# Causal masks of an attention round: one GpSimd instruction for four heads, placed between two butterflies

## The chip, the cores and the metric

The kernel runs on one core of a Trainium2 chip. The metric is the device time of one launch in microseconds (us), the median of several executions.

## The reference

One transformer block for a batch of 4, with 512 tokens of width 512 each. The attention has 16 heads of 32 channels. Its mask is applied after the softmax, so a masked weight is set to zero and the row isn't normalised again:

```python
h = _layernorm(x, axis=-1) * (1 + ca) + sa
q, k, v = ...                                     # h @ W + b, 16 heads of 32, rope on q and k
attn = jnp.einsum('bhqd,bhkd->bhqk', q, k) * scale
attn = jax.nn.softmax(attn, axis=-1)
tril = jnp.tril(jnp.ones((Tl, Tl), dtype=attn.dtype))
attn = attn * tril[None, None, :, :]
out = jnp.einsum('bhqk,bhkd->bhqd', attn, v)
x = x + ga * (out @ Wo + bo)
h = _layernorm(x, axis=-1) * (1 + cb) + sb
# FFN of 2048 channels: Hadamard transform, up and gate, silu(gate) * up, Hadamard transform, down
x = x + gb * ffn(h)
```

## The kernel before

The attention takes 16 blocks (m): 4 batches times 4 groups of 4 heads. A block has 4 rounds (q), one for each 128 query tokens. In a round TensorE makes the scores of four heads, VectorE their row maxima, ScalarE their exponentials, TensorE transposes the weights one round later, ScalarE copies them into `probs_t`, and GpSimd zeroes the masked half of each head's diagonal 128x128 tile. The sums over the values of a block are taken in two pairs of query tiles, in rounds 0 and 1 of the next block (`sums`), once their masks are done. In between TensorE works on the projections of later blocks. GpSimd also has one step of the rotary embedding in each round, and in most rounds of the first twelve blocks two pieces (128x512) of a butterfly on the down weight of the FFN, which is stored to memory for later. Then a projection stage and the FFN follow, each engine taking its instructions in program order.

Of the kernel before, what the change touches and what calls it, by code (L numbers as in the profile page):

```python
# [26 lines left out]
P = 128  # L27
# [3 lines left out]
NT = T // P  # L31
# [3 lines left out]
HG = P // HS  # L35
G = NH // HG
U = HG * NT
# [15 lines left out]
def wait_apart(engine, passed, *waits):  # L53


    for semaphore, value in waits:
        engine.wait_ge(semaphore, value)
    engine.sem_inc(passed, 1)
# [83 lines left out]
def x_home(t, b):  # L142

    return (t["tile_b"][:], t["arena"][:, 2 * NT:3 * NT, :], t["tile_a"][:], t["arena"][:, 3 * NT:4 * NT, :])[b]
# [8 lines left out]
def stage_attention(nc, a, sem, bank, t):  # L153
# [7 lines left out]
    with ctx:  # L161
        def sb(name, shape, dt=F32):
            return ctx.enter_context(nc.sbuf_tensor(name, shape, dt))
# [16 lines left out]
        probs = sb("probs", [P, HG, T])  # L180

        probs_t = [sb(f"probs_t{pair}", [P, HG, 2 * (pair + 1), 2 * P]) for pair in range(2)]
# [33 lines left out]
        s = {n: sem("b_" + n) for n in names.split()}  # L216
# [14 lines left out]
        M = B * G  # L231
# [20 lines left out]
        FLY_AT = {}  # L252
# [18 lines left out]
        def qk_freed(kind, m):  # L271

            return 2 * m + "qk".index(kind) + 1
# [31 lines left out]
        def turned(*use):  # L305

            return TURN[use] + 1
# [103 lines left out]
        def _(pe):  # L411
# [100 lines left out]
            def sums(m, pair):  # L512

                end = 2 * pair + 1
                if pair == 0 and m:
                    pe.wait_ge(s["vo_free"], m)
                pe.wait_ge(s["v_free"], (m // G + 1) * NT)
                pe.wait_ge(s["masked"], m * U + 2 * (pair + 1) * HG)
                for j in range(end + 1):
                    skip = P if j == end else 0  # L520
                    for h in range(HG):
                        hs = slice(h * HS, (h + 1) * HS)
                        ins = nc.tensor.matmul(vo[hs, 2 * pair * P + skip:2 * (pair + 1) * P], v_sb[:, m // G % 2, j, m % G * P + h * HS:m % G * P + (h + 1) * HS],
                                               probs_t[pair][:, h, j, skip:2 * P], start=j == 0, stop=j == end)
                ins.then_inc(s["av_done"], 1)
# [37 lines left out]
            for m in range(M):  # L563
                b, g = divmod(m, G)
                for q in range(NT):
                    u0 = m * U + q * HG
# [5 lines left out]
                    if q == 0 and m:  # L572
                        sums(m - 1, 0)
# [3 lines left out]
                    if work:  # L577
                        kind, i, lo, hi = work[0]
# [8 lines left out]
                    if q == 1 and m:  # L587
                        sums(m - 1, 1)
                        inv_transposes(m - 1)
# [446 lines left out]
        @block.gpsimd  # L1036
        def _(pool):

            for at, name in ((R_BO, "L0_attn_bo"), (R_WUG, "L0_ffn_Wscale_ug"), (R_SUU, "L0_ffn_SU_ug"),
                             (R_SUD, "L0_ffn_SU_dp")):  # L1040
                src = a[name].rearrange("(r p) -> r p", p=P)
                pool.dma_start(rows[at:at + src.shape[0], :], src).then_inc(s["scale_rows_loaded"], 16)

            def power(b):

                pool.wait_ge(s["vareps_done"], b + 1)
                nc.gpsimd.tensor_tensor(rstd[:], var_eps[:], t["neg_half"][:], ALU.pow).then_inc(s["rstd_done"], 1)

            def rope_cos(m, which):
                pool.wait_ge(s["qk_free"], qk_freed("qk"[which], m))  # L1050
                if m >= 2:
                    pool.wait_ge(s["sc_done"], (m - 1) * NT)
                nc.gpsimd.tensor_tensor(qk_rot[:, m % 2, which, :], qk_raw[:, which, :], rope[0][:],
                                        ALU.mult).then_inc(s["cos_done"], 1)

            def rope_add(m, which):
                pool.wait_ge(s["sin_done"], 2 * m + which + 1)
                pool.wait_ge(s["cos_done"], 2 * m + which + 1)
                nc.gpsimd.tensor_tensor(qk_rot[:, m % 2, which, :], qk_rot[:, m % 2, which, :], qk_swap[:, which, :],
                                        ALU.add).then_inc(s["rotated"], 1)  # L1060

            def split_wo_lo(kb):
                pool.wait_ge(s["wo_hi_done"], kb + 1)
                nc.gpsimd.tensor_tensor(wo_lo[:, kb, :], wo_raw[:, kb, :], wo_hi[:, kb, :].bitcast(F32),
                                        ALU.subtract).then_inc(s["wo_split"], 1)

            def split_ot_lo(b, kb):
                pool.wait_ge(s[f"ot_hi_done{b}"], kb + 1)
                hi, lo = ot_parts[b]
                raw = ot_raw[b][:, kb, :] if b < B - 1 else attn_out[:, kb % 2, :]  # L1070
                nc.gpsimd.tensor_tensor(lo[:, kb, :], raw, hi[:, kb, :].bitcast(F32),
                                        ALU.subtract).then_inc(s[f"ot_split{b}"], 1)

            def add_bias(i):


                pool.wait_ge(s[f"x{i // NT}_loaded"], 16)
                if i == 0:
                    pool.wait_ge(s["gab_loaded"], 16 * 2)
                x = x_home(t, i // NT)[:, i % NT, :]  # L1080
                nc.gpsimd.tensor_tensor(x, x, gab[:, 2 * (i // NT) + 1, :], ALU.add).then_inc(s["x_ready"], 1)

            def mask(uu):

                u = uu % U
                q, h = u // HG, u % HG
                wait_apart(pool, s["pool_passed"], (s["turn_free"], turned("probs", uu) + 2))
                v = probs_t[q // 2][:, h, q, q % 2 * P:(q % 2 + 1) * P]
                nc.gpsimd.affine_select(out=v, in_=v, compare_op=ALU.is_ge, fill=0.0, base=0,  # L1089
                                        pattern=[[1, P]], channel_multiplier=-1).then_inc(s["masked"], 1)  # L1090

            def fly(b, i):

                level, (half, op) = i // FLY_PIECES, divmod(i % FLY_PIECES, 2)
                if level == 0:
                    pool.wait_ge(s["wd_loaded"], (b + 1) * 16)
                else:
                    pool.wait_ge(s["butterfly"], b * FLIES + level * FLY_PIECES)
                n = P << level
                v, w = (wdn[:, (level + k) % 2, :].rearrange("p (m a n) -> p m a n", a=2, n=n) for k in range(2))  # L1100
                m = INTER // (2 * n)
                ms, ns = ((slice(half * m // 2, (half + 1) * m // 2), slice(0, n)) if m > 1
                          else (slice(0, 1), slice(half * n // 2, (half + 1) * n // 2)))
                nc.gpsimd.tensor_tensor(w[:, ms, op, ns], v[:, ms, 0, ns], v[:, ms, 1, ns],  # L1104
                                        (ALU.add, ALU.subtract)[op]).then_inc(s["butterfly"], 1)

            pool.wait_ge(s["c_zero"], 1)
            power(0)
            pool.wait_ge(s["tables_loaded"], 16 * 2)
            for which in range(2):  # L1110
                rope_cos(0, which)
                if which == 0:
                    rope_add(0, which)

            for m in range(M):
                b, g = divmod(m, G)
                for q in range(NT):
                    u0 = m * U + q * HG
                    if (m, q) == (0, 1):
                        power(1)  # L1120
                    if b < B - 2 and (g, q) == (2, 2):
                        power(b + 2)
                    if u0:
                        mask(u0 - 4)
                        mask(u0 - 3)
                    if m < M - 1:
                        (rope_cos, rope_add)[q % 2](m + 1, q // 2)
                    if u0:
                        mask(u0 - 2)
                        mask(u0 - 1)  # L1130
                    if (m, q) in FLY_AT:
                        k, pieces = FLY_AT[m, q]
                        for i in pieces:
                            fly(k, i)
                    for kb in POOL_WO.get((m, q), ()):
                        split_wo_lo(kb)
                    for of, kb in POOL_OT.get((m, q), ()):
                        split_ot_lo(of, kb)
                    for i in POOL_X.get((m, q), ()):
                        add_bias(i)  # L1140
            for h in range(HG):
                mask(M * U - HG + h)
            split_ot_lo(3, 2)
            for kb in range(KB):
                split_ot_lo(2, kb)
# [719 lines left out]
```

## Time and profile before

| | before |
|---|---|
| device time, median of 3 | 1028.18 us (1027.68 to 1033.32) |
| the profiled execution, its own time | 1031.31 us |
| its span | 1029.5 us |
| PE busy | 972.5 us (94%) |
| PE weight loads busy | 731.5 us (71%) |
| DVE busy | 681.7 us (66%) |
| ACT busy | 431.2 us (42%) |
| POOL busy | 336.6 us (33%) |
| from 200 to 250 us, in the attention: PE, DVE, ACT, POOL busy | 46.44, 43.45, 41.09, 43.22 us of 50 |

PE is TensorE, PEld its weight loads, DVE VectorE, ACT ScalarE, POOL GpSimd, SP the engine that issues most transfers. L12 is line 12 of the kernel. The page's 40 slices (each 25.7 us, the digit is the busy share in tenths) show the attention in the first 16:

```text
PE   4899989999999999876899999999999999999998
DVE  5788787798787796876445555545545455545788
ACT  4388888888888886355211111111111111111100
POOL 1479588587797767653200000000000000000000
PEclk9899999999999999887999999999999999999999
```

PEclk is the granted TensorE clock in tenths of full speed.

### The profile page before, as it was taken

How to read it: one execution, taken by the hardware profiler on the slowest of the kernel's cores; microseconds unless marked ns; L12 is line 12 of the kernel's file. 1: busy time of each engine (PE TensorE's matmuls, PEld its weight loads, DVE VectorE, ACT ScalarE, POOL GpSimd, SP SyncE). 2: the span in 40 equal slices, each digit the busy share in tenths (PEclk: the TensorE clock that was granted, in tenths of full speed). 3: DMA queues.
4: the chain of work that ended last, by engine and by line, in shares of the span. 5: the costliest groups of instructions: out<-in, count | busy, mean ns of one | idle time of the engine just before them, and what ended most of it. 6: DMA issues, size and time to landing. Idle time of an engine off the chain costs nothing.

```text
span 1029.5 us, 15026 instructions
## 1 busy us (share of the span) xinstructions
PE 972.5 (94%) x5337; PEld 731.5 (71%) x5337; DVE 681.7 (66%) x1115; ACT 431.2 (42%) x1026; POOL 336.6 (33%) x443
## 2 busy tenths in 40 slices
PE   4899989999999999876899999999999999999998
PEld 2666666566666666654688888888888888888886
DVE  5788787798787796876445555545545455545788
ACT  4388888888888886355211111111111111111100
POOL 1479588587797767653200000000000000000000
PEclk9899999999999999887999999999999999999999
DMA  9102400502202601510521120210302102100242
GB/s 336 69 1 93 133 12 22 198 30 77 68 12 94 215 2 63 203 43 1 122 41 21 27 35 1 42 21 3 55 4 41 21 1 41 21 1 1 82 133 92
DMA packets 109482, 63.84 MB, mean 62 GB/s; under 512 B 89224, under 2 KB 90060, under 8 KB 107872
## 3 DMA queue, kind: packets, MB, share of 16 engines
q1 hardware_dynamic: 106592, 56.56, 19.5%
q10 hardware_dynamic: 2688, 6.29, 1.6%
q8 instruction: 43, 0.70, 0.3%
q14 instruction: 31, 0.25, 0.1%
q0 software_dynamic: 128, 0.03, 0.0%
HBM read 47.11 MB, written 15.75 MB: 61 GB/s over the span
## 4 chain that ended last, share of the span: by engine, by line
PE 50%; DVE 1%; issue 0%; DVEq 0%
PE bank L1676 34%; PE bank L1694 16%; PE bank L1162 1%; DVE gab L1792 1%; DVE arena L1796 0%; DVE act_f L1748 0%; DVE pair_x_hi L1754 0%; DVEq L1795 0%; DVE pair_x_lo L1756 0%; DVEq L1736 0%; DVEq L1746 0%
## 5 line engine op out<-in xcount | busy, mean ns | idle before, releaser
L1723 ACT ACTIVATE act_f<-bank,ffn_scale 128x512 f32<-128x512 f32 x64 | 44.1, 689 | 400.6 <-PE bank L1676 400.6
L931 DVE TENSOR_REDUCE neg_max<-bank 128x1 f32<-128x512 f32 x256 | 158.8, 682 | 53.4 <-PE bank L508 53.2
L690 ACT ACTIVATE probs<-bank,neg_max 128x512 f32<-128x512 f32 x256 | 174.7, 698 | 15.7 <-DVE neg_max L931 15.1
L1748 DVE SCALAR_TENSOR_TENSOR act_f<-bank,ffn_scale,act_f 128x512 f32<-128x512 f32 x64 | 48.0, 750 | 181.0 <-PE bank L1676 180.9
L671 ACT ACTIVATE probs_t<-bank 128x128 f32<-128x128 f32 (+3 forms) x256 | 106.4, 445 | 45.6 <-PE bank L532 45.4
L532 PEld LDWEIGHTS bank<-ident,probs 128*128 128x128 f32 x640 | 74.6, 141 | 69.3 <-issue 54.2
L532 PE MATMUL bank<-ident,probs 128*128 128x128 f32 x640 | 106.5, 281 | 4.2 <-ACT ht_f L641 2.4
L1089 POOL TENSOR_SCALAR_AFFINE_SELECT probs_t<-probs_t 128x128 f32<-128x128 f32 x256 | 82.2, 332 | 79.4 <-ACT probs_t L671 77.7
L1767 DVE TENSOR_TENSOR arena<-bank,arena 128x512 f32<-128x512 f32 x112 | 77.2, 690 | 40.5 <-PE bank L1694 37.4
L1676 PE MATMUL bank<-h_hi,wug_hi 128*128 128x512 f32 x256 | 100.4, 392 | 1.8 <-DVEq L1736 1.8
L1676 PE MATMUL bank<-h_lo,wug_hi 128*128 128x512 f32 x256 | 100.2, 392 | 0.0
L1676 PE MATMUL bank<-h_hi,wug_lo 128*128 128x512 f32 x256 | 100.2, 391 | 0.0
L1694 PE MATMUL bank<-wdn_hi,pair_x_hi 128*128 128x512 f32 x256 | 99.6, 389 | 0.0
L1694 PE MATMUL bank<-wdn_hi,pair_x_lo 128*128 128x512 f32 x256 | 99.6, 389 | 0.0
L1676 PE MATMUL bank<-h_hi,pair_w_hi 128*128 128x512 f32 x256 | 99.6, 389 | 0.0
L1676 PE MATMUL bank<-h_lo,pair_w_hi 128*128 128x512 f32 x256 | 99.6, 389 | 0.0
L1676 PE MATMUL bank<-h_hi,pair_w_lo 128*128 128x512 f32 x256 | 99.6, 389 | 0.0
L1694 PE MATMUL bank<-wdn_lo,pair_x_hi 128*128 128x512 f32 x256 | 99.6, 389 | 0.0
L1104 POOL TENSOR_TENSOR wdn<-wdn 128x512 f32<-128x512 f32 x64 | 90.7, 1426 | 1.8 <-DMA wdn<-in_L_ffn_W_down 0.9
L508 PE MATMUL bank<-qk_rot 32*128 32x512 f32 x512 | 73.1, 640 | 14.4 <-ACT probs L690 10.5
L1676 PEld LDWEIGHTS bank<-h_hi,wug_hi 128*128 128x128 f32 x256 | 48.3, 189 | 12.3 <-DVEq L1736 2.2
L1676 PEld LDWEIGHTS bank<-h_hi,wug_lo 128*128 128x128 f32 x256 | 48.5, 189 | 10.2
(229 smaller groups left out, 1796.3 us busy)
## 6 DMA issues: line engine op xcount, KB each, us to landing
tile_a<-in_L_attn_x SPq DMA_DIRECT2D x4, 1024.0 KB, 6.6
wdn<-in_L_ffn_W_down SPq DMA_DIRECT2D x4, 1024.0 KB, 4.9
tile_b<-in_L_wmod SPq DMA_DIRECT2D x4, 1024.0 KB, 6.7
wd_d<-wdn SPq DMA_DIRECT2D x4, 1024.0 KB, 9.0
raw_ug<-in_L_ffn_W_up SPq DMA_DIRECT2D x28, 128.0 KB, 3.0
raw_ug<-in_L_ffn_W_gate SPq DMA_DIRECT2D x28, 128.0 KB, 3.1
raw_dn<-wd_d SPq DMA_DIRECT2D x56, 64.0 KB, 2.3
attn_d<-attn_out SPq DMA_DIRECT2D x12, 256.0 KB, 2.0
```

The costliest lines, as they stand in the source:

```text
L508: ins = nc.tensor.matmul(s_bank[h][:], qk_rot[hs, m % 2, 0, q * P:(q + 1) * P], qk_rot[hs, m % 2, 1, :], start=True, stop=True)
L532: ins = nc.tensor.transpose(out[:, j * P:(j + 1) * P], probs[:, uu % HG, j * P:(j + 1) * P], t["ident"][:])
L671: nc.scalar.activation(probs_t[q // 2][:, h, 0:q + 1, q % 2 * P:(q % 2 + 1) * P], turn_bank[TURN["probs", uu] % 2][:, 0:(q + 1) * P].rearr ...
L690: nc.scalar.activation(probs[:, u % HG, :], s_bank[u % HG][:], ACT.Exp, bias=neg_max[:, m % 2, u:u + 1], accum_out=row_sum[:, m % 2, u:u + ...
L931: nc.vector.tensor_reduce(neg_max[:, m % 2, u:u + 1], s_bank[h][:], AX.X, ALU.max, negate=True).then_inc(s["neg_max_done"], 1)
L1089: nc.gpsimd.affine_select(out=v, in_=v, compare_op=ALU.is_ge, fill=0.0, base=0, pattern=[[1, P]], channel_multiplier=-1).then_inc(s["maske ...
L1104: nc.gpsimd.tensor_tensor(w[:, ms, op, ns], v[:, ms, 0, ns], v[:, ms, 1, ns], (ALU.add, ALU.subtract)[op]).then_inc(s["butterfly"], 1)
L1676: ins = nc.tensor.matmul(bk[ib % 2][:], w[:, which, kb, ib * P:(ib + 1) * P], h[:, kb, b * T:(b + 1) * T], start=kb == 0 and n == 0, stop= ...
L1694: ins = nc.tensor.matmul(y_bank[(n_ * NT + tt) % YB][:], x[:, half, ib, ts], w[:, ib, :], start=ib == 0 and n == 0, stop=ib == EB - 1 and ...
L1723: nc.scalar.activation(act_f[:, ib % 2, :], g_bank[ib % 2][:], ACT.Silu, scale=fs[:, 1, e * EB + ib:e * EB + ib + 1]).then_inc(s["silu_don ...
L1748: nc.vector.scalar_tensor_tensor(out=f, in0=u_bank[ib % 2][:], scalar=fs[:, 0, e * EB + ib:e * EB + ib + 1], in1=f, op0=ALU.mult, op1=ALU. ...
L1767: nc.vector.tensor_tensor(acc[:, at, :], y_bank[i % YB][:], acc[:, at, :], ALU.add).then_inc(s["acc_done"], 1)
```

## The change

GpSimd now has one mask instruction for all four heads of a round, 64 instead of 256 in all. It waits until the last head's copy is done and stands behind the rotary step and the first butterfly piece of the round, ahead of the second piece; before, two masks stood ahead of the rotary step and two behind it. TensorE's wait for the masks counts rounds instead of heads.

```diff
--- before.py
+++ after.py
@@ -515,7 +515,7 @@
                 if pair == 0 and m:
                     pe.wait_ge(s["vo_free"], m)
                 pe.wait_ge(s["v_free"], (m // G + 1) * NT)
-                pe.wait_ge(s["masked"], m * U + 2 * (pair + 1) * HG)
+                pe.wait_ge(s["masked"], m * NT + 2 * (pair + 1))
                 for j in range(end + 1):
                     skip = P if j == end else 0
                     for h in range(HG):
@@ -1080,14 +1080,13 @@
                 x = x_home(t, i // NT)[:, i % NT, :]
                 nc.gpsimd.tensor_tensor(x, x, gab[:, 2 * (i // NT) + 1, :], ALU.add).then_inc(s["x_ready"], 1)
 
-            def mask(uu):
-
-                u = uu % U
-                q, h = u // HG, u % HG
-                wait_apart(pool, s["pool_passed"], (s["turn_free"], turned("probs", uu) + 2))
-                v = probs_t[q // 2][:, h, q, q % 2 * P:(q % 2 + 1) * P]
+            def mask(m, q):
+
+                last = m * U + (q + 1) * HG - 1
+                wait_apart(pool, s["pool_passed"], (s["turn_free"], turned("probs", last) + 2))
+                v = probs_t[q // 2][:, :, q, q % 2 * P:(q % 2 + 1) * P]
                 nc.gpsimd.affine_select(out=v, in_=v, compare_op=ALU.is_ge, fill=0.0, base=0,
-                                        pattern=[[1, P]], channel_multiplier=-1).then_inc(s["masked"], 1)
+                                        pattern=[[0, HG], [1, P]], channel_multiplier=-1).then_inc(s["masked"], 1)
 
             def fly(b, i):
 
@@ -1120,26 +1119,22 @@
                         power(1)
                     if b < B - 2 and (g, q) == (2, 2):
                         power(b + 2)
-                    if u0:
-                        mask(u0 - 4)
-                        mask(u0 - 3)
                     if m < M - 1:
                         (rope_cos, rope_add)[q % 2](m + 1, q // 2)
+                    k, pieces = FLY_AT.get((m, q), (0, ()))
+                    for i in pieces[:1]:
+                        fly(k, i)
                     if u0:
-                        mask(u0 - 2)
-                        mask(u0 - 1)
-                    if (m, q) in FLY_AT:
-                        k, pieces = FLY_AT[m, q]
-                        for i in pieces:
-                            fly(k, i)
+                        mask(*divmod(m * NT + q - 1, NT))
+                    for i in pieces[1:]:
+                        fly(k, i)
                     for kb in POOL_WO.get((m, q), ()):
                         split_wo_lo(kb)
                     for of, kb in POOL_OT.get((m, q), ()):
                         split_ot_lo(of, kb)
                     for i in POOL_X.get((m, q), ()):
                         add_bias(i)
-            for h in range(HG):
-                mask(M * U - HG + h)
+            mask(M - 1, NT - 1)
             split_ot_lo(3, 2)
             for kb in range(KB):
                 split_ot_lo(2, kb)
```

## Rows read from the trace of the kernel before

**Rows 1.** Waits of TensorE from 40 to 450 us: waiter, releaser: us, times, longest.

```profile
PE bank L508 <- ACT probs L690: 10.5, 35, 0.8
```

**Rows 2.** Groups of GpSimd by line: count | busy us, mean ns | idle before, releaser.

```profile
L1104 POOL TENSOR_TENSOR wdn<-wdn 128x512 f32<-128x512 f32 x64 | 90.7, 1426 | 1.8 <-DMA wdn<-in_L_ffn_W_down 0.9
L1089 POOL TENSOR_SCALAR_AFFINE_SELECT probs_t<-probs_t 128x128 f32<-128x128 f32 x256 | 82.2, 332 | 79.4 <-ACT probs_t L671 77.7 <-issue 0.4
```

**Rows 3.** Timeline from 200 to 212 us: start, duration, instructions [idle before, releaser].

```profile
205.95 1.29 POOL L1053 TENSOR_TENSOR qk_rot<-qk_raw,rope_cos 128x512 f32<-128x512 f32 x1
...
208.01 0.29 POOL L1089 TENSOR_SCALAR_AFFINE_SELECT probs_t<-probs_t 128x128 f32<-128x128 f32 x1 [0.52 <-ACT probs_t L671]
...
208.27 2.96 POOL L1104 TENSOR_TENSOR wdn<-wdn 128x512 f32<-128x512 f32 x2
...
208.48 1.61 DVE L785 TENSOR_TENSOR qk_swap<-qk_swap,rope_sin 128x512 f32<-128x512 f32 x1
...
211.37 0.59 PEld L523 LDWEIGHTS bank<-probs_t,arena 128*32 128x32 f32 x16 [0.29 <-issue]
```

## The prediction

> The change acts in the attention, where TensorE is busy nearly all the time and its only frequent wait is for the exponentials, 10.5 us in total; it never waits for a mask or for a rotary step of GpSimd [rows 1]. So GpSimd isn't what sets the end.
>
> What goes: 256 masks of 332 ns mean, 82.2 us busy, with 79.4 us of idle time before them [rows 2]. What comes: 64 masks of four heads. I have no row of that shape. Its bounds are 332 ns (only the fixed part counts) and four times that, 1.33 us, so GpSimd's busy time falls by between 61 and 0 us. None of it is on the path.
>
> What moves: the rotary product and the first butterfly piece no longer wait for two masks, and the mask is done later. In the block shown, the last head's mask ends at 208.30 and the sums that need it load weights at 211.37, 3.1 us later [rows 3]. The first butterfly piece (1.43 us, [rows 2]) can run in the idle time before the last copy, so the one long mask would end near 209.3, or 210.1 if the butterfly piece is in the way: still ahead of the sums. The second piece ends within the same round as before. The sum on the path is 0 us.
>
> A side effect: in the block shown VectorE's rotary product beside the two butterfly pieces took 1.61 us [rows 3]. With GpSimd's work moved, such overlaps shift and some maxima come earlier or later; that can touch only the 10.5 us of waits for exponentials [rows 1], so I give it some 2 us either way, with a slight lean to faster.
>
> The strongest way to slower: the long mask and the piece ahead of it delay the sums in each of the 16 blocks by 0.5 us, or push VectorE's work, and the time is 1036 us.
>
> I predict 1027.5 us, with a range of 1023 to 1031.5 us. Chances: faster by over 0.5% 0.10, within 0.5% 0.83, slower by over 0.5% 0.07.

## The result, and the profile after

The kernel became slower by half a per cent.

| | before | after |
|---|---|---|
| device time, median of 20 | 1027.97 us | 1033.49 us |
| lowest to highest | 1025.78 to 1033.32 us | 1031.72 to 1034.49 us |
| ratio after / before | | 1.0049, 95% interval 1.0040 to 1.0058 |
| span of the profiled execution | 1029.5 us | 1030.4 us |
| PE, DVE, ACT, POOL busy | 972.5, 681.7, 431.2, 336.6 us | 965.0, 693.8, 430.7, 304.0 us |

The two spans differ by less than the medians, because the page of before is of an execution that took 1031.31 us, more than its median, and the page of after of one that took 1032.18 us, less than its median. The granted TensorE clock of before was 0.87 and 0.82 from 400 to 450 and from 450 to 500 us, against 0.97 and 0.89 in the page of after. So the two traces are best compared inside the attention, up to some 390 us, where the granted clock was 1.00 in both but for 0.97 of both from 40 to 60 us. From 390 to 395 us before had 0.79 and after 1.00.

GpSimd's busy time fell by 32.6 us. VectorE's rose by 12.1 us with the same 1115 instructions. The two costliest groups of GpSimd in the trace of after (instructions, shapes, count | busy us, mean ns | idle before, releaser) answer to [rows 2]:

```profile
L1103 POOL TENSOR_TENSOR wdn<-wdn 128x512 f32<-128x512 f32 x64 | 89.7, 1402 | 1.7 <-DMA wdn<-in_L_ffn_W_down 1.7
L1088 POOL TENSOR_SCALAR_AFFINE_SELECT probs_t<-probs_t 128x512 f32<-128x512 f32 x64 | 45.3, 709 | 68.1 <-ACT probs_t L671 67.3
```

The merged mask took 709 ns, and all masks 45.3 us where they took 82.2 us. The waits of TensorE from 40 to 450 us, after (waiter, releaser: us, times, longest):

```profile
PE bank L508 <- ACT probs L690: 11.3, 35, 0.8
...
PE bank L532 <- ACT probs_t L671: 4.1, 7, 1.3
PE bank L532 <- ACT ht_f L641: 3.0, 2, 1.6
...
PE bank L480 <- DVE tile_a L761: 1.3, 1, 1.3
```

and the answers to them before, beside [rows 1]:

```profile
PE bank L532 <- ACT ht_f L641: 2.4, 2, 1.3
PE bank L532 <- ACT probs_t L671: 1.8, 4, 0.8
```

Still no wait for a mask: L523, the sums, isn't in either list. But the four waits shown sum to 19.7 us after and 14.7 us before (10.5 + 2.4 + 1.8; L480 has none in the list of before), 5.0 us more. By the starts of the scores in the two traces, after is behind before by 1.45 us at block 0 round 2, 2.31 us at block 1 round 0, 3.63 us at block 1 round 3, 4.1 us at block 5, 4.9 us at block 9 and 5.2 us at blocks 11 to 14. The 5.2 us is nearly the whole difference of the medians (5.5 us), and it comes in a few rounds, not in all 64. At the end of the attention it is 4.2 us, because this execution of before then lost 1.6 us in the stretch with the lower clock, which after didn't have.

The timeline of after from 211 to 217 us is the place of [rows 3], 4 us later:

```profile
211.99 0.64 POOL L1088 TENSOR_SCALAR_AFFINE_SELECT probs_t<-probs_t 128x512 f32<-128x512 f32 x1 [0.96 <-ACT probs_t L671]
212.32 0.86 DVE L785 TENSOR_TENSOR qk_swap<-qk_swap,rope_sin 128x512 f32<-128x512 f32 x1
212.60 1.70 POOL L1103 TENSOR_TENSOR wdn<-wdn 128x512 f32<-128x512 f32 x1
...
215.34 1.45 PEld L523 LDWEIGHTS bank<-probs_t,arena 128*32 128x32 f32 x32 [0.29 <-issue]
```

The mask ends at 212.63 and the sums begin at 215.34, 2.7 us later. So the path that the prediction looked at was indeed free.

What grew in the main is VectorE's work on SBUF tiles. In round 1 of block 0 VectorE normalises the next batch (L761), and TensorE waits to transpose it (L480). Before, from 50 to 55 us (start us, duration us, instructions):

```profile
50.39 1.91 DVE L761 TENSOR_SCALAR tile_a<-tile_a,mean_var,rstd 128x512 f32<-128x512 f32 x4
...
54.37 0.29 POOL L1089 TENSOR_SCALAR_AFFINE_SELECT probs_t<-probs_t 128x128 f32<-128x128 f32 x1 [4.89 <-ACT probs_t L671]
```

After, from 49 to 54.7 us:

```profile
49.81 1.31 POOL L1053 TENSOR_TENSOR qk_rot<-qk_raw,rope_cos 128x512 f32<-128x512 f32 x1
50.39 3.36 DVE L761 TENSOR_SCALAR tile_a<-tile_a,mean_var,rstd 128x512 f32<-128x512 f32 x4
51.06 1.48 POOL L1103 TENSOR_TENSOR wdn<-wdn 128x512 f32<-128x512 f32 x1
...
53.80 0.66 PE L480 MATMUL bank<-ident,tile_a 128*128 128x128 f32 x4 [1.34 <-DVE tile_a L761]
```

Before, GpSimd had sat 4.89 us in the wait of a mask while VectorE normalised. After, it ran a rotary step and a butterfly piece there, the four instructions took 3.36 instead of 1.91 us, and TensorE waited 1.34 us.

Of VectorE's instructions from 40 us to the end of the attention, four groups that take all their tensors from SBUF grew: the normalisations L761 (12 instructions) from 7.8 to 9.9 us, the casts L771 (12) from 7.5 to 8.2, the splits L773 (12) from 11.2 to 14.7, the accumulations L822 (4) from 5.0 to 5.2. These 40 together went from 31.5 to 38.0 us. The largest such group went the other way: the rotary products L785 (30) fell from 32.2 to 29.8 us. With them the 70 instructions took 63.7 us before and 67.8 us after. The 254 row maxima, which read PSUM, took 157.6 us in both. The Trainium skill, page "SBUF — State Buffer", section "Who interferes with whom", says that VectorE's copies, casts and tensor_scalar operations in their two-port modes, and its operations with two SBUF inputs beside a GpSimd instruction that reads SBUF, contend with GpSimd for a shared pair of ports, and that the second to come is blocked for the whole instruction of the first. The traces agree in this: the groups whose time changed are of these kinds.

### The profile page after: what moved, and what is told of

It reads as the page before. It is cut to its first block, busy times and chain, and to the rows that moved or that the text cites. A ratio compares the mean times of both kernels' runs of the same rounds, so it can differ in the third digit from the quotient of the medians.

```text
span 1030.4 us, 14642 instructions
## 1 busy us (share of the span) xinstructions
PE 965.0 (94%) x5337; PEld 724.9 (70%) x5337; DVE 693.8 (67%) x1115; ACT 430.7 (42%) x1026; POOL 304.0 (30%) x251
## 4 chain that ended last, share of the span: by engine, by line
PE 50%; DVE 1%; issue 0%; DVEq 0%
PE bank L1671 34%; PE bank L1689 16%; PE bank L1157 1%; DVE gab L1787 1%; DVE arena L1791 0%; DVE act_f L1743 0%; DVE pair_x_hi L1749 0%; DVEq L1790 0%; DVE pair_x_lo L1751 0%; DVEq L1731 0%; DVEq L1741 0%
## 5 line engine op out<-in xcount | busy, mean ns | idle before, releaser
L1088 POOL TENSOR_SCALAR_AFFINE_SELECT probs_t<-probs_t 128x512 f32<-128x512 f32 x64 | 45.3, 709 | 68.1 <-ACT probs_t L671 67.3
L1053 POOL TENSOR_TENSOR qk_rot<-qk_raw,rope_cos 128x512 f32<-128x512 f32 x32 | 42.2, 1321 | 45.7 <-ACT qk_raw L650 45.2
```

## The experiments

The first four were timed together, with the kernel before at 1028.35 us; the last two later, with it at 1029.51 us. Each ratio is to the kernel before as timed beside it. "SBUF instructions" are the 40 named above; the 30 rotary products are given beside them where they change the picture.

### Waits put back in every round

```diff
+            def hold(uu):
+                wait_apart(pool, s["pool_passed"], (s["turn_free"], turned("probs", uu) + 2))
...
+                    if u0:
+                        hold(u0 - 3)
                     if m < M - 1:
                         (rope_cos, rope_add)[q % 2](m + 1, q // 2)
                     k, pieces = FLY_AT.get((m, q), (0, ()))
+                    if u0:
+                        hold(u0 - 1)
                     for i in pieces[:1]:
                         fly(k, i)
```

> The changed kernel, still with one mask of four heads between the two butterfly pieces, but with two waits put back that the old masks had carried: in every round GpSimd's rotary step waits for the copy of the second head, and the first butterfly piece waits for the copy of the last. Theory A (GpSimd's two-input instructions start earlier and now run beside VectorE's work on SBUF tiles, which grows: the four normalisations of the first block took 3.36 us together where they took 1.91 us before; the masks' waits had kept GpSimd back): the time is back at the old 1028 us, within 1.5 us. Rival B (one long mask, done later, or fewer and longer instructions, makes the sums or something else late): the waits only delay GpSimd further, and the time stays at 1033.5 us or grows.

Measured: 1032.28 us, ratio 1.0048 (1.0029 to 1.0067). Theory A, in this form, fell. The loss of round 1 of block 0 was gone (1.44 us down to 0), but 1.3 us were lost in round 1 of block 1 as in the changed kernel, and the SBUF instructions still took 37.8 us: the splits L773 rose to 18.3 us while the casts and normalisations fell. That GpSimd's long instructions, held back in one place, met VectorE's work in another is how these figures are read here.

### Four masks of one head in the new place

```diff
-                        mask(*divmod(m * NT + q - 1, NT))
+                        for uu in range(u0 - 4, u0):
+                            mask(uu)
```

with `mask` and TensorE's wait as before the change.

> Four masks of one head each, as before the change, but placed as after it: rotary step, first butterfly piece, four masks, second piece. Theory A (placement lets GpSimd start before the copies): 1033.5 us, within 1.5 us, with the four normalisations of the first block at about 3.4 us. Rival B (the merged instruction costs the time): 1028 us.

Measured: 1027.28 us, ratio 0.9989 (0.9979 to 0.9999). So the new place, by itself, cost nothing in sum; it is with the merged mask in it that the kernel is slower. The SBUF instructions took 25.0 us, less than the 31.5 us before the change. But the four normalisations of block 0 took 2.98 us here too, not 1.91 us: the fall came elsewhere. This left open why merging costs, since it takes work away. In this kernel the first three masks also wait for earlier copies than the merged one.

### Waits put back in three rounds

```diff
+                    if (m, q) in ((0, 2), (0, 3), (1, 2)):
+                        hold(u0 - 3)
...
+                    if (m, q) in ((0, 2), (0, 3), (1, 2)):
+                        hold(u0 - 1)
```

in the places of the first experiment.

> The changed kernel with the two waits (rotary step for the second head's copy, first butterfly piece for the last head's copy) in three rounds alone: rounds 2 and 3 of block 0 and round 2 of block 1. By the starts of the scores in the two traces, the changed kernel falls 1.44, 0.87 and 1.31 us behind the old one at just these places, 3.6 us of the 5.2 us by which it is behind at block 14. Theory A: the time falls by about 3.6 us, to some 1030 us. If the loss is spread over all rounds, or comes from the mask itself, it falls by 0 to 0.5 us, to 1033 us.

Measured: 1029.41 us, ratio 1.0012 (0.9998 to 1.0026), as expected. The four normalisations were back at their old time, by the timeline of this kernel from 50.5 to 56 us (of an execution that took 1036.42 us, the longest of its ten):

```profile
51.93 1.91 DVE L761 TENSOR_SCALAR tile_a<-tile_a,mean_var,rstd 128x512 f32<-128x512 f32 x4
```

So some 4 us of the loss (1.0049 against 1.0012) hang on how GpSimd's instructions fall against VectorE's in three rounds, with the merged mask left as it is.

### One of the two waits in every round

```diff
+                    if u0:
+                        hold(u0 - 1)
                     for i in pieces[:1]:
                         fly(k, i)
```

> The changed kernel with one of the two waits in every round: only the first butterfly piece waits for the last head's copy; the rotary step starts as early as in the changed kernel. Theory A, by the overlaps in the trace: the rotary steps beside VectorE's work stay (of the loss of 1.44 us about half, and most of 0.87 and 1.31 us), so some 2 to 3.5 us of the 5.5 us stay and the time is 1030 to 1031.5 us. If butterfly pieces alone did it, 1028 us; if rotary steps alone, 1033.5 us.

Measured: 1035.64 us, ratio 1.0073 (1.0048 to 1.0098), from four runs: above all three expectations, and no faster than the change itself. Whether it is slower than the change isn't shown, since the interval overlaps that of the change (1.0040 to 1.0058). The SBUF instructions took 39.4 us, the most of all kernels here, and the splits among them 19.3 us. So holding back one piece in every round gained nothing, though both waits in three rounds gained some 4 us.

### Four masks that all wait for the last copy

Against the second experiment one value is changed:

```diff
-                wait_apart(pool, s["pool_passed"], (s["turn_free"], turned("probs", uu) + 2))
+                wait_apart(pool, s["pool_passed"], (s["turn_free"], turned("probs", uu | (HG - 1)) + 2))
```

> The same four masks of one head in the new place as in the kernel that took 1027.28 us, but each waits for the copy of the last head of the round, as the merged mask does. So it differs from the changed kernel (1033.5 us) in the number of instructions alone: four of about 0.29 us, 1.1 us in all, for one of 0.64 us. Theory C (where VectorE is busy on SBUF tiles, each of its instructions is held up by one GpSimd instruction in turn, so four short masks are four cheap turns, and after one merged mask the butterfly piece of 1.3 us has its turn): 1027 to 1028.5 us, and VectorE's 40 normalising, casting, splitting and accumulating instructions (12, 12, 12 and 4) take about 25 to 28 us together, as 25.0 with four masks, against 38.0 in the changed kernel. Rival D (the early start of the first three masks is what helped, since less of GpSimd's work is left after the last copy): at 1.1 us of masks behind the last copy it is as slow as the changed kernel or slower, 1033 us or more.

Measured: 1026.92 us, ratio 0.9966 (0.9949 to 0.9982), with the SBUF instructions at 26.3 us and the rotary products at 26.4 us. Theory C held (the time is 0.1 us under its range) and rival D fell: the same place, the same wait and more work for GpSimd, and the kernel is 0.8% faster than the changed one (1.0049 / 0.9966 = 1.0083). The turns can be read in round 1 of block 4, where VectorE casts and splits two tiles. The changed kernel, timeline from 146.5 to 153 us:

```profile
148.10 0.42 DVE L771 CAST pair_x_hi<-ht_f 128x512 fp32r<-128x512 f32 x1
148.21 0.80 POOL L1088 TENSOR_SCALAR_AFFINE_SELECT probs_t<-probs_t 128x512 f32<-128x512 f32 x1 [0.32 <-ACT probs_t L671]
148.56 1.00 DVE L773 TENSOR_TENSOR pair_x_lo<-ht_f,pair_x_hi 128x512 fp32r<-128x512 f32 x1
148.99 1.70 POOL L1103 TENSOR_TENSOR wdn<-wdn 128x512 f32<-128x512 f32 x1
...
149.48 1.49 DVE L771 CAST pair_x_hi<-ht_f 128x512 fp32r<-128x512 f32 x1
150.79 1.32 POOL L1053 TENSOR_TENSOR qk_rot<-qk_raw,rope_cos 128x512 f32<-128x512 f32 x1
151.00 1.66 DVE L773 TENSOR_TENSOR pair_x_lo<-ht_f,pair_x_hi 128x512 fp32r<-128x512 f32 x1
152.08 1.74 POOL L1103 TENSOR_TENSOR wdn<-wdn 128x512 f32<-128x512 f32 x1
152.59 0.68 DVE L931 TENSOR_REDUCE neg_max<-bank 128x1 f32<-128x512 f32 x1
```

The kernel with four masks and one wait, timeline from 147.5 to 152.5 us:

```profile
148.96 0.67 DVE L771 CAST pair_x_hi<-ht_f 128x512 fp32r<-128x512 f32 x1
149.30 2.36 POOL L1089 TENSOR_SCALAR_AFFINE_SELECT probs_t<-probs_t 128x128 f32<-128x128 f32 x4
149.66 0.69 DVE L773 TENSOR_TENSOR pair_x_lo<-ht_f,pair_x_hi 128x512 fp32r<-128x512 f32 x1
150.26 0.51 DVE L771 CAST pair_x_hi<-ht_f 128x512 fp32r<-128x512 f32 x1
...
150.81 0.69 DVE L773 TENSOR_TENSOR pair_x_lo<-ht_f,pair_x_hi 128x512 fp32r<-128x512 f32 x1
151.50 1.29 DVE L931 TENSOR_REDUCE neg_max<-bank 128x1 f32<-128x512 f32 x2
151.63 1.28 POOL L1104 TENSOR_TENSOR wdn<-wdn 128x512 f32<-128x512 f32 x1
```

In the first, VectorE's four instructions wait for the mask, a butterfly piece and a rotary step in turn, and the row maxima behind them begin at 152.59, 4.49 us after 148.10. In the second the maxima begin at 151.50, 2.54 us after 148.96: VectorE's instructions have only short masks beside them, the masks take 2.36 us because they wait too, and the butterfly piece comes when VectorE is at the row maxima, which read PSUM. From the scores of round 2 to those of round 3 it then took 6.98 us in the changed kernel and 5.40 us in this one.

But this round isn't where the changed kernel lost its time. The kernel before met the same collision there, by its timeline from 143 to 149 us:

```profile
144.16 0.56 DVE L771 CAST pair_x_hi<-ht_f 128x512 fp32r<-128x512 f32 x1
144.75 0.69 DVE L773 TENSOR_TENSOR pair_x_lo<-ht_f,pair_x_hi 128x512 fp32r<-128x512 f32 x1
144.84 3.17 POOL L1104 TENSOR_TENSOR wdn<-wdn 128x512 f32<-128x512 f32 x2
145.36 1.50 DVE L771 CAST pair_x_hi<-ht_f 128x512 fp32r<-128x512 f32 x1
146.90 1.66 DVE L773 TENSOR_TENSOR pair_x_lo<-ht_f,pair_x_hi 128x512 fp32r<-128x512 f32 x1
148.48 0.68 DVE L931 TENSOR_REDUCE neg_max<-bank 128x1 f32<-128x512 f32 x1
```

That is 4.32 us from 144.16 to 148.48, and 6.81 us from scores to scores. Here four masks gained 1.4 us on the kernel before, and the merged mask lost 0.2 us. Where the changed kernel lost most, in block 0, four masks lost too, by the timeline of this kernel from 50.5 to 56 us:

```profile
51.97 3.73 DVE L761 TENSOR_SCALAR tile_a<-tile_a,mean_var,rstd 128x512 f32<-128x512 f32 x4
```

Over the attention the starts of the scores add up like this against the kernel before. From round 1 of block 0 to round 0 of block 1 the changed kernel lost 2.3 us and this one 2.7 us; in this I leave out 1.6 us that it lost in round 2 of block 0, with a granted clock of 0.70 from 55 to 60 us where before had 1.00. In round 2 of block 1 the changed kernel lost 1.3 us and this one gained 0.4 us. In the rounds of blocks 4, 7 and 8 with a step of over 0.15 us the changed kernel lost 1.4 us and this one gained 4.8 us (and gave back 1.2 us in blocks 4 and 10). TensorE's waits for exponentials, for copies of the weights and of normalised tiles and for the normalised tile were, from 40 to 450 us, 12.5 us (8.7 + 0.9 + 1.2 + 1.7) here, against 14.7 us before and 19.7 us in the changed kernel:

```profile
PE bank L508 <- ACT probs L690: 8.7, 33, 0.6
...
PE bank L480 <- DVE tile_a L761: 1.7, 1, 1.7
```

### Two masks of two heads

```diff
-                        mask(*divmod(m * NT + q - 1, NT))
+                        for hs in (slice(0, 2), slice(2, 4)):
+                            mask(*divmod(m * NT + q - 1, NT), hs)
```

> The changed kernel with two masks of two heads in the place of one of four, both waiting for the copy of the last head. Theory C: between one and four masks, 1029 to 1032 us, with VectorE's 40 SBUF instructions at 29 to 35 us together. Rival D: 1033 us or more, as one mask. If it is the merging as such that costs (an access to several heads in one instruction is slow for another reason), also 1033 us.

Measured: 1028.54 us, ratio 0.9986 (0.9969 to 1.0003), with the SBUF instructions at 30.4 us. The ratio lies between those of one and four masks, as expected; the time is half a microsecond under the expected range. It is clearly below that of one mask, but its interval overlaps that of four (0.9949 to 0.9982), so by the times alone two and four aren't told apart. By the number of mask instructions in a round, with the same place and the same wait: one 1.0049 and 38.0 us, two 0.9986 and 30.4 us, four 0.9966 and 26.3 us. With the 30 rotary products it is 67.8, 59.5 and 52.7 us (63.7 us before). TensorE's four waits sum to 19.7, 13.2 and 12.5 us.

## Why the prediction was wrong

The prediction was 1027.5 us, between 1023 and 1031.5 us, with 0.83 on no difference over half a per cent. Measured were 1033.49 us against 1027.97 us, a ratio of 1.0049 (1.0040 to 1.0058): at the very edge of half a per cent, but clearly slower and above the range.

**The main cause.** In the attention GpSimd's instructions ran beside VectorE's work on SBUF tiles in another way than before and made it slower, and that work stands ahead of the row maxima, the exponentials and the transposes that TensorE waits for. VectorE's 40 normalising, casting, splitting and accumulating instructions of the attention grew from 31.5 to 38.0 us, and TensorE's waits for what hangs on it from 14.7 to 19.7 us (12.5 us with four masks in the new place). Of the two things that the change does, the new place and the merging, it is the merging in this place that turns the sum to a loss: with the new place and the new wait kept and only the number of mask instructions in a round set back to four, the kernel took 1026.92 us, 0.9966 of the kernel before; with two masks 0.9986; with one, as changed, 1.0049. The 40 instructions took 26.3, 30.4 and 38.0 us in these three.

The timelines show the way. Where both engines have work waiting, a VectorE instruction on SBUF tiles takes longer by nearly what is left of the GpSimd instruction beside it: a cast that takes 0.42 us alone took 1.49 us where it began with 1.2 us of a butterfly piece of the down weight left. A mask of one head is short (0.29 us); after the one merged mask (0.64 us) come butterfly pieces or steps of the rotary embedding of 1.3 us. In round 1 of block 4 a cast, a split, a cast and a split took 4.49 us until the row maxima with the merged mask and 2.54 us with four masks.

The loss and this gain don't lie in the same rounds, though. In that round of block 4 the kernel before had taken 4.32 us. Four masks in the new place gained over the kernel before in blocks 4, 7 and 8 (4.8 us by the starts of the scores), and the merged mask gave this up and lost 1.4 us there. In round 2 of block 1 it lost 1.3 us more, where four masks gained 0.4 us. But 2.3 us of the 5.2 us by which the changed kernel was behind at block 14 were lost in block 0 and came with the new place: there the rotary step and a butterfly piece no longer wait for a mask and run beside VectorE's four normalisations, which took 3.36 us instead of 1.91 us, and with four masks in the same place and with the same wait they took 3.73 us.

Point by point:

- *TensorE waits for no mask, and the sums have slack; the mask's path costs 0 us.* Right. In the block shown the slack was 3.1 us before and 2.7 us after, and TensorE has no wait for a mask in either trace.
- *GpSimd's busy time falls by 0 to 61 us.* Right, 32.6 us in all; the mask of four heads took 709 ns, inside the bounds of 332 ns and 1.33 us. None of it was gain, as said.
- *The overlaps of GpSimd and VectorE shift, which touches only the 10.5 us of waits for exponentials, some 2 us either way with a lean to faster.* This is the step that failed. Its sign and its size were guessed. VectorE's rotary product of 1.61 us beside two butterfly pieces already showed that a collision costs time, but it was taken as a side effect of one round, and the instructions that stand right ahead of the row maxima had no term in the sum. There the collisions cost: 31.5 us grew to 38.0 us, while the 30 rotary products, the kind that the prediction looked at, fell from 32.2 to 29.8 us. And it touched more than the waits for exponentials: those grew by 0.8 us only, the waits for ScalarE's copies of the weights by 2.3 us, for its copies of normalised tiles by 0.6 us and for a normalised tile itself by 1.3 us, 5.0 us in all, against 5.2 us by which the attention was behind at block 14 and 5.5 us between the medians.
- *The strongest way to slower: the mask delays the sums, or VectorE's work is pushed; 1036 us.* The second half of it is what happened, for 5.5 us, and 0.07 on slower by over half a per cent was little for it.
- *GpSimd isn't what sets the end.* True of its own results, and misleading: it is off the path, but it takes turns with an engine that isn't.

The first explanation of the result was half right. It blamed the place alone: before, the waits of the masks had held GpSimd back while VectorE normalised. In three chosen rounds this held: with these waits put back there alone the kernel took 1029.41 us, ratio 1.0012 (0.9998 to 1.0026). But put back in every round they gave 1032.28 us, ratio 1.0048 (1.0029 to 1.0067), and only the one ahead of the butterfly pieces, in every round, 1035.64 us, ratio 1.0073 (1.0048 to 1.0098). VectorE's 12 splits took 14.7 us in the changed kernel and 18.3 and 19.3 us in these two, so the long instructions seem to have been moved onto other VectorE work. And four single masks in the new place, each with its own wait as before the change and no wait put back, took 1027.28 us, no slower than before.

What stays open: that the engines exclude each other for whole instructions and take turns is read from timelines and from which kinds of instruction grew; no run isolated it. The rounds in which time was lost or gained are read from one trace of each kernel, and these executions differ in the granted clock. Whether the four-mask kernel's own gain (0.9966 with one wait, 0.9989 with separate waits) is due to the waits wasn't tested further; the two were timed at different times, and their intervals overlap (0.9949 to 0.9982 and 0.9979 to 0.9999).

## What to carry to other kernels

An instruction of GpSimd that is off the path isn't free where VectorE works on SBUF tiles ahead of something that the path needs: before merging, lengthening or moving GpSimd work, list VectorE's SBUF instructions near it and compare their durations, alone and overlapped. Merging small GpSimd instructions saves GpSimd's time, but it takes away the short turns in between; here several short ones next to a VectorE burst, with the long ones behind it, were worth more than the saved time. Waits that kept the two apart gained in three chosen rounds and nothing when put in every round, so such a wait has to be placed round by round. And a round that shows a mechanism well needn't be the one that lost the time: look at the same round in the kernel before.

## What the runs showed of the hardware that wasn't expected

- Over the attention four masks of one head cost VectorE less than one mask of four (26.3 against 38.0 us for the 40 instructions), though they are more work and though in block 0 they cost it more (3.73 against 3.36 us for four normalisations): a mask took at least 282 ns for one head, 400 ns for two and 634 ns for four, 1.13 us against 0.63 us for a round.
- Beside GpSimd instructions, VectorE's fp32 cast of 128x512 went from 0.42 to 1.49 us and its two-input split from 0.69 to 1.66 us. The row maxima out of PSUM (157.6 us for 254) and, reading one SBUF tile, the statistics of the normalisation (7.4 us for 12) and the shuffle (22.6 us for 60 entries) took the same before and after.
- The durations of GpSimd's instructions hold their waits: in the kernel with four masks and one wait, four masks beside VectorE's cast and split instructions have 2.36 us in the timeline, and those of the next round, 6 us later, 1.02 us. A fall or rise of GpSimd's busy time isn't by itself a change of work.
